# Turning the activations of a gated feed-forward by transposing DMAs

## The edit

The item's mask now multiplies the first product's bank directly. ScalarE rectifies the result into a float16 high half (`high`), and VectorE takes the low half (`low`), both in rows. One transposing DMA on SyncE's queue turns the pair, 128 x 1024 float16, into a ring of four turned tiles (`aT`). The last item is still turned by TensorE. The count's state is doubled at each step instead of kept, so that it is 1 only at the first peak, and the multiplication with the comparison's result is left out. The stores of the results stand between the transposes in the same queue.

```diff
     def sync(sp):
-        for s in range(ST):
+        def store(s):
             sp.wait_ge(result_ready, s + 1)
             sp.dma_start(out[s * P:(s + 1) * P, :], result[:, s % 2, :]).then_inc(result_stored[s % 2], 16)
+        for u in range(LAST):
+            sp.wait_ge(low_done, u + 1)
+            if u >= TURNS:
+                sp.wait_ge(w2_done, u - TURNS + 1)
+            sp.dma_start_transpose(aT[:, u % TURNS], act_pair[:, u % 2].rearrange("p i n -> p (i n)")).then_inc(turned[u % TURNS], 16)
+            if u % QT == QT - 2 and u >= QT:
+                store(u // QT - 1)
+        store(ST - 1)
...
-        pool.memset(goes_on[:], 1.0).then_inc(zeros_ready, 1)
+        pool.memset(goes_on[:], 2.0).then_inc(zeros_ready, 1)
...
-        def turned(u):
-            act.wait_ge(aT_filled, u + 1)
+        def high(u):
+            act.wait_ge(act_done, u + 1)
             if u >= 2:
-                act.wait_ge(w2_done, u - 1)
-            act.activation(aT_h[:, u % 2].rearrange("p f t -> p (f t)"), banks[:, 4 + u % 2, :], ACT.Copy
-                           ).then_inc(aT_hi_done, 1)
+                act.wait_ge(turned[(u - 2) % TURNS], 16 * ((u - 2) // TURNS + 1))
+            act.activation(act_pair[:, u % 2, 0], act_f[:, u % 2, :], ACT.Relu).then_inc(high_done, 1)
...
-        def turned(u):
+        def low(u):
-            dve.wait_ge(aT_hi_done, u + 1)
-            dve.tensor_tensor(aT_l[:, u % 2].rearrange("p f t -> p (f t)"), banks[:, 4 + u % 2, :],
-                              aT_h[:, u % 2].rearrange("p f t -> p (f t)"), ALU.subtract).then_inc(aT_lo_done, 1)
+            dve.wait_ge(high_done, u + 1)
+            dve.scalar_tensor_tensor(act_pair[:, u % 2, 1], act_f[:, u % 2, :], 0.0, act_pair[:, u % 2, 0],
+                                     ALU.max, ALU.subtract).then_inc(low_done, 1)
...
             dve.wait_ge(mid_filled, u + 1)
-            dve.scalar_tensor_tensor(relu[:, par, :], banks[:, 2 + par, :], 0.0, is_peak[:, par, :],
-                                     ALU.max, ALU.mult).then_inc(relu_done, 1)
-            turned(u - 1)
+            low(u - 1)
             dve.wait_ge(count_done, u + 1)
-            dve.wait_ge(relu_done, u + 1)
-            if u >= 2:
-                dve.wait_ge(aT_filled, u - 1)
-            dve.scalar_tensor_tensor(act_f[:, par, :], count[:, par, :], 1.0, relu[:, par, :],
+            dve.scalar_tensor_tensor(act_f[:, par, :], count[:, par, :], 1.0, banks[:, 2 + par, :],
                                      ALU.is_equal, ALU.mult).then_inc(act_done, 1)
...
         def second(u):
-            pe.wait_ge(aT_lo_done, u + 1)
+            if u == LAST:
+                pe.wait_ge(last_low, 1)
+            else:
+                pe.wait_ge(turned[u % TURNS], 16 * (u // TURNS + 1))
...
             item(u)
-            turn_back(u - 1)
             second(u - 2)
...
-        turn_back(ITEMS - 1)
+        turn_last()
         second(ITEMS - 2)
         second(ITEMS - 1)
```

More of the change, by code:

```diff
@@ L1106, in ffn @@
     AT_XT, AT_LR, PREPS = 0, 1, 2
-    PREP_BANK, Y_BANK = 7, 6
+    PREP_BANK, Y_BANK, TURN_BANK = 7, 6, 4
+    TURNS, LAST = 4, ITEMS - 1
     DEN_BANK = [0, 1, 3, 5]
@@ L1130, in ffn @@
     count = carve(arena, AT_PROBS[0, 1] + 4096, (2, N), F32)
-    relu = carve(arena, AT_PROBS[1, 0], (2, N), F32)
+    act_pair = carve(arena, AT_PROBS[1, 0], (2, 2, N), F16)
     act_f = carve(arena, AT_PROBS[1, 0] + 4096, (2, N), F32)
-    aT_h = carve(arena, AT_PROBS[1, 1], (2, RT, P), F16)
-    aT_l = carve(arena, AT_PROBS[1, 1] + 2048, (2, RT, P), F16)
-    result = carve(arena, AT_PROBS[1, 1] + 4096, (2, D), F32)
+    aT = carve(arena, AT_PROBS[1, 1], (TURNS, 2 * RT, P), F16)
+    result = carve(arena, AT_SUMS[0] + 4096, (2, D), F32)
     b2_f = carve(arena, AT_SUMS[0], (D,), F32)
@@ L1158, in ffn @@
     mid_filled = sem("mid_filled")
-    aT_filled = sem("aT_filled")
     w2_done = sem("w2_done")
@@ L1163, in ffn @@
     count_done = sem("count_done")
-    relu_done = sem("relu_done")
     act_done = sem("act_done")
-    aT_hi_done = sem("aT_hi_done")
-    aT_lo_done = sem("aT_lo_done")
+    high_done = sem("high_done")
+    low_done = sem("low_done")
+    turned = [sem(f"turned{i}") for i in range(TURNS)]
+    last_turned = sem("last_turned")
+    last_high = sem("last_high")
+    last_low = sem("last_low")
     result_ready = sem("result_ready")
@@ L1211, in lr_hi, with high_last @@
             act.activation(lr_h[:, s * P:(s + 1) * P], banks[:, PREP_BANK, 0:P], ACT.Copy).then_inc(prep_hi, 1)
-        def turned(u):
-            if u < 0:
-                return
-            act.wait_ge(aT_filled, u + 1)
+        def high(u):
+            act.wait_ge(act_done, u + 1)
             if u >= 2:
-                act.wait_ge(w2_done, u - 1)
-            act.activation(aT_h[:, u % 2].rearrange("p f t -> p (f t)"), banks[:, 4 + u % 2, :], ACT.Copy
-                           ).then_inc(aT_hi_done, 1)
+                act.wait_ge(turned[(u - 2) % TURNS], 16 * ((u - 2) // TURNS + 1))
+            act.activation(act_pair[:, u % 2, 0], act_f[:, u % 2, :], ACT.Relu).then_inc(high_done, 1)
+        def high_last():
+            act.wait_ge(last_turned, 1)
+            act.wait_ge(w2_done, LAST - TURNS + 1)
+            act.activation(aT[:, LAST % TURNS, 0:RT].rearrange("p f t -> p (f t)"), banks[:, TURN_BANK, :], ACT.Relu
+                           ).then_inc(last_high, 1)
         root(0)
@@ L1229, in scalar @@
             s, q = divmod(u, QT)
-            turned(u - 1)
+            if u > 0:
+                high(u - 1)
             if s + 1 < ST:
@@ L1237, in scalar @@
                     lr_hi(s + 1)
-        turned(ITEMS - 1)
+        high_last()
     def vector(dve):
@@ L1277, in lr_lo, with low_last @@
                               ALU.subtract).then_inc(prep_free, 1)
-        def turned(u):
+        def low(u):
             if u < 0:
                 return
-            dve.wait_ge(aT_hi_done, u + 1)
-            dve.tensor_tensor(aT_l[:, u % 2].rearrange("p f t -> p (f t)"), banks[:, 4 + u % 2, :],
-                              aT_h[:, u % 2].rearrange("p f t -> p (f t)"), ALU.subtract).then_inc(aT_lo_done, 1)
+            dve.wait_ge(high_done, u + 1)
+            dve.scalar_tensor_tensor(act_pair[:, u % 2, 1], act_f[:, u % 2, :], 0.0, act_pair[:, u % 2, 0],
+                                     ALU.max, ALU.subtract).then_inc(low_done, 1)
+        def low_last():
+            dve.wait_ge(last_high, 1)
+            dve.scalar_tensor_tensor(aT[:, LAST % TURNS, RT:].rearrange("p f t -> p (f t)"), banks[:, TURN_BANK, :], 0.0,
+                                     aT[:, LAST % TURNS, 0:RT].rearrange("p f t -> p (f t)"), ALU.max, ALU.subtract
+                                     ).then_inc(last_low, 1)
         def finish(u):
@@ L1348, in vector @@
                     lr_lo(s + 1)
-        turned(ITEMS - 1)
+        low_last()
         for u in range(ITEMS - 3, ITEMS):
@@ L1392, in first @@
                 if u >= 2:
-                    pe.wait_ge(relu_done, u - 1)
+                    pe.wait_ge(act_done, u - 1)
                 pair_product(pe, banks[:, 2 + u % 2, :], lambda k: (xT_h[:, k, rows], xT_l[:, k, rows]),
@@ L1415, in item, with turn_last @@
                 first()
[L1417 to L1423, removed]
+        def turn_last():
+            pe.wait_ge(act_done, LAST + 1)
             for a in range(RT):
-                last = pe.transpose(banks[:, 4 + u % 2, a * P:(a + 1) * P], act_f[:, u % 2, a * P:(a + 1) * P], ident[:])
-            last.then_inc(aT_filled, 1)
+                last = pe.transpose(banks[:, TURN_BANK, a * P:(a + 1) * P], act_f[:, LAST % 2, a * P:(a + 1) * P], ident[:])
+            last.then_inc(last_turned, 1)
         def second(u):
@@ L1431, in second @@
             s, q = divmod(u, QT)
-            pe.wait_ge(aT_lo_done, u + 1)
+            if u == LAST:
+                pe.wait_ge(last_low, 1)
+            else:
+                pe.wait_ge(turned[u % TURNS], 16 * (u // TURNS + 1))
             if q == 0 and s > 0:
                 pe.wait_ge(result_ready, s)
-            pair_product(pe, banks[:, Y_BANK, :], lambda a: (aT_h[:, u % 2, a, :], aT_l[:, u % 2, a, :]),
+            pair_product(pe, banks[:, Y_BANK, :], lambda a: (aT[:, u % TURNS, a, :], aT[:, u % TURNS, RT + a, :]),
                          lambda a: (w2_h[:, q, a, :], w2_l[:, q, a, :]), range(RT),
```

## The program it belongs to

```python
lr = xf @ m1
mask_logits = jnp.einsum('bl,lxy->bxy', lr, m2) + mb
quant_mask = jnp.argmax(mask_logits, axis=-1)      # one of D2=64, for each of D1=32
w = w1p[j, quant_mask]
mid = jnp.einsum('ai,aji->aj', xf, w)
relu = jax.nn.relu(mid)
v = w2p[j, quant_mask]
res = jnp.einsum('ai,aij->aj', relu, v) + b2
```

## Baseline

| what | before |
|---|---|
| median of 3 runs | 441.17 us (439.83 to 441.84) |
| profiled execution | 437.68 us |
| span of its slowest core | 435.9 us (431.4 to 435.9 over the cores) |
| TensorE matmul busy | 406.0 us, 93% |
| VectorE busy | 350.0 us, 80% |
| ScalarE busy | 211.7 us, 49% |
| DMA, mean rate | 108 GB/s |

### One profiled run, no edit

One profiled execution on the slowest core, in us unless ns is written; L12 is line 12 of the kernel. 1 busy time (PEld: TensorE's weight loads), 2 busy tenths in 40 slices (PEclk: granted clock), 3 DMA queues, 4 the chain that ended last, 5 costly groups with the idle time before them and its releaser, 6 DMA issues.

```text
span 435.9 us, 6029 instructions; the slowest of 8 cores (431.4 to 435.9 us)
## 1 busy us (share of the span) xinstructions
PE 406.0 (93%) x2150; PEld 149.3 (34%) x2150; DVE 350.0 (80%) x682; ACT 211.7 (49%) x369; POOL 246.0 (56%) x127
## 2 busy tenths in 40 slices
PE   1989999999989999999999999999838999999996
PEld 0444343343332222222222222222323545555553
DVE  2567898899889889888888887767479879889872
ACT  4365333744258667766676767899700101101110
POOL 1074386999757989989899798986902001000000
PEclk9999999999999999999999999999968999999999
DMA  7979999989977600600023000460000000000000
GB/s 212 309 180 259 236 147 302 332 252 314 323 245 175 207 2 1 194 0 2 1 77 118 2 0 2 97 195 0 25 0 2 2 0 24 2 0 26 0 26 24
DMA packets 25422, 46.98 MB, mean 108 GB/s; under 512 B 4256, under 2 KB 14128, under 8 KB 25136
## 3 DMA queue, kind: packets, MB, share of 16 engines
q1 hardware_dynamic: 20784, 29.81, 26.0%
q0 software_dynamic: 4608, 16.78, 12.1%
HBM read 29.11 MB, written 9.44 MB: 88 GB/s over the span
## 4 chain that ended last, share of the span: by engine, by line
PE 68%; DVE 11%; SPq 8%; DMA 6%; ACT 4%; issue 2%; POOL 1%; ACTq 0%; DVEq 0%
PE banks L1049 13%; PE banks L1036 13%; PE banks L145 8%; PE banks L1012 8%; SPq L324 8%; PE banks L146 7%; PE banks L147 7%; DMA arena<-in_w 4%; PE banks L1055 3%; DVE banks L519 2%; DVE maxima L935 2%; PE banks L646 2%; PE banks L1425 2%; PE banks L628 2%; DMA arena<-in_ctxT 2%
## 5 line engine op out<-in xcount | busy, mean ns | idle before, releaser
L903 ACT ACTIVATE arena<-banks 128x512 f32<-128x512 f32 x256 | 134.6, 601 | 45.5 <-PE banks L1036 44.1
L935 DVE TENSOR_REDUCE maxima<-banks 128x1 f32<-128x512 f32 x144 | 93.4, 686 | 18.3 <-PE banks L1012 17.3
L1036 PE MATMUL banks<-Q_stack,K_stack 98*128 98x512 f16 x256 | 84.3, 382 | 1.8 <-DMA Q_stack<-shift 1.6
L519 DVE CUSTOM_DVE_ANT_0 banks<-banks,arena 128x512 f32<-128x512 f32 x112 | 74.0, 724 | 5.9 <-PE banks L677 5.8
L1049 PE MATMUL banks<-arena,V 128*32 128x512 f32 x512 | 69.0, 604 | 0.6 <-ACT arena L889 0.6
L854 POOL TENSOR_TENSOR arena<-arena 128x1536 f32<-128x1536 f32 (+1 forms) x16 | 50.8, 3177 | 18.5 <-ACT arena L903 18.5
L1012 PE MATMUL banks<-K_stack,Q_stack 97*128 97x512 f16 x144 | 55.1, 383 | 1.6 <-DVE maxima L935 0.6
L953 DVE TENSOR_TENSOR banks<-banks,arena 128x512 f32<-128x512 f32 (+1 forms) x59 | 48.3, 818 | 9.9 <-ACT arena L903 9.6
L1036 PEld LDWEIGHTS banks<-Q_stack,K_stack 98*128 98x128 f16 x256 | 22.6, 97 | 90.2 <-ACT arena L903 71.3
L859 POOL TENSOR_TENSOR arena<-arena 128x1536 f32<-128x1536 f32 (+1 forms) x16 | 50.9, 3181 | 2.3
L864 POOL TENSOR_TENSOR arena<-arena 128x1536 f32<-128x1536 f32 (+1 forms) x15 | 48.5, 3235 | 2.2
(11 more groups left out here) (137 smaller groups left out, 544.3 us busy)
## 6 DMA issues: line engine op xcount, KB each, us to landing
arena<-in_w POOLq DMA_DIRECT2D x16, 512.0 KB, 10.4
w_spilled<-arena POOLq DMA_DIRECT2D x16, 512.0 KB, 8.6
K_stack<-w_spilled SPq DMA_DIRECT2D x6, 1024.0 KB, 9.1
arena<-in_ctxT SPq DMA_DIRECT2D x8, 512.0 KB, 7.3
K_stack<-arena SPq DMA_DIRECT2D x32, 128.0 KB, 7.0
K_stack<-V SPq DMA_DIRECT2D x16, 128.0 KB, 6.9
arena<-w_spilled SPq DMA_DIRECT2D x2, 1024.0 KB, 13.7
arena<-in_WkT SPq DMA_DIRECT2D x2, 512.0 KB, 5.6
```

The source lines that it names most:

```text
L519: dve.tensor_tensor_reduce(out=bank, in0=bank, in1=mask_b[:, c * N:(c + 1) * N], scale=1.0, scalar=LOWEST, op0=ALU.add, op1=ALU.max, accum ...
L903: act.activation(probs[u % 2, jj][:, h, :], banks[:, score_bank(SCORES * u + q), :], ACT.Exp).then_inc(exp_done, 1)
L935: dve.tensor_reduce(maxima[:, g, column:column + 1], bank, AX_X, ALU.max).then_inc(slot_free, 1)
L1036: pe.matmul(banks[:, score_bank(n), :], K[0:ROWS, h, j // ST, g, j % ST * P:(j % ST + 1) * P], Q[0:ROWS, g, h, :], start=True, stop=True). ...
```

## Forecast, written ahead of the run

TensorE was taken to set the end of the feed-forward, where the change acts. The sum was 441.2 - 6.6 (transposes removed) + 3.4 (transfers exposed at start and end) = 438.0 us, range 433.5 to 452 us.

## Timing with the edit

Change in run time: -0.46%.

The changed kernel took 439.44 us (median of 20 runs) against 441.49 us for the kernel before (20 runs); the ratio is 0.9954, with a 95% interval of 0.994 to 0.9969. Timed again later (12 and 17 runs), where both kernels were faster, it took 435.46 against 435.85 us, ratio 0.9994 (0.9979 to 1.0009). So the change is worth something between nothing and half a per cent. The ratios are estimated from the fast runs alone, without the few in which the cores of one die or of both ran at a lower clock, and so differ a little from the quotient of the medians. A profiled execution is one execution: the one of before took 437.68 us, the one of after 440.64 us, and their spans must not be set against each other.

What follows compares the result with a forecast made beforehand.

Steps and rivals of the forecast that it cites:

- the band within 0.5%: Outcome for the whole kernel: time within 0.5% of the kernel before, chance 0.20; faster had 0.45, slower 0.35.
- TensorE loses 0.44 us an item, all of it on the path: In the feed-forward, 15 of 16 groups of transposes leave TensorE at 0.44 us each, 6.6 us less, wholly on the path.
- A transfer of about 4 us: Each transposing transfer in the feed-forward was estimated at 4 us, between bounds of 2.0 and 7.0 us from other transfers.
- The rival of 7 us: Transfers of 7 us make two items take 13.3 us instead of 11.2, kernel near 452 us; slower by over 0.5%: 0.35.
- Transfers hidden in the steady stretch, up to 4.9 us: In the feed-forward's steady stretch, TensorE's other work hides a transfer of up to 4.9 us, so none is lost.
- 1.7 us lost at the start: At the feed-forward's start the pipeline fills about as badly as at its end, leaving 1.7 us of the transfer exposed.
- 1.7 us lost at the end: At the feed-forward's end only 2.3 us hide item 14's transfer of 4 us, so 1.7 us are lost.
- VectorE's missing pass "brings nothing by itself": The rectifying pass, 0.67 us an item, leaves VectorE in the feed-forward without gain, since VectorE does not end the items.
- the 3.4 us for the ends: Exposed transfer time at the feed-forward's start and end, 1.7 us each, added to the sum as 3.4 us.

## Review

### Why the prediction was right, and which of its steps were not

The main cause of the measured outcome: turning by DMA does take the transposes off TensorE, 15 x 0.44 = 6.6 us, but TensorE then waits for the transfers wherever the pipeline is not full, and gives back more than that, 7 to 8 us; what remains of a gain comes from VectorE's shorter work. With the transfers put in alone, VectorE left as it was, the kernel took 441.00 us against 435.85 us before. With VectorE's shorter work alone and every transpose left on TensorE it took 433.95 us against 436.32 us, its feed-forward 100.7 us on average over the cores, where the whole change has 101.8 us and the kernel before 102.5 us. Both together took 435.46 us beside the run with the transfers alone, and 439.44 us against 441.49 us when the change was first timed. With all transfers running but the second products reading a fixed tile, so that TensorE waits for no transfer, the feed-forward took 94.3 us against 101.8 us with the change.

The forecast was 438.0 us, 3.2 us less than the 441.17 us known then, within a range of 433.5 to 452 us. The measured 439.44 us lies in the range, and the gain of 2.0 us has the forecast direction and is somewhat smaller; in the second timing it was 0.4 us, where an interval of 0.9979 to 1.0009 allows none. Both gains, 0.46% and 0.06%, lie in the band within 0.5%, which had a chance of 0.20. That the sum came near was in part luck: two of its steps were wrong in opposite ways. The losses below are taken against the kernel with every transpose on TensorE and VectorE's work already shorter, and count as the forecast does, with all 15 groups of transposes as saved.

- TensorE loses 0.44 us an item, all of it on the path: right. In the stretch without row changes, items follow each other every 5.61 us and no longer every 6.05 us.
- A transfer of about 4 us: the size was off to the good side. The landing took 3.1 us as a median and 4.9 us at most; the few of over 4.5 us were just hidden between row changes, where 4.9 us were to be had. The rival of 7 us did not come about.
- Transfers hidden in the steady stretch, up to 4.9 us: right between row changes, wrong at them. There VectorE's residual waits for the turn of the next tile's heads, which TensorE does only after a second product, so the low half and its transfer come late. Of the 13 groups of transposes that leave the stretch from the first to the fourteenth second product, 5.7 us, only 3.4 us came (82.8 to 79.4 us), which is 2.3 us lost. With that turn moved ahead of the second product, the stretch fell from 79.4 to 76.8 us.
- 1.7 us lost at the start, because 2.3 us of other work would hide the transfer there as at the end: this is the step that was mis-sized. The first second product ended 15.0 us after the first maximum, and 11.4 us with all items turned by TensorE, though that kernel turns two groups more by then; so 3.6 + 0.9 = 4.5 us were lost. On the slowest core of the first profile nothing hid the transfer: TensorE's last matmul before it ended at 340.4 us, the low half at 340.75 us, and the product began at 344.02 us. TensorE stood for 3.6 us, and most cores then ran eight to twelve of the next 12 matmuls at half the clock; in the first profile the cores that kept the full clock ended that product at 13.5 and 13.6 us, the others at 15.0 to 15.7 us. With only the first item turned by TensorE again, the kernel took 431.66 us against 436.32 us before. Part of the wait is VectorE's order: ScalarE had item 0's high half ready at 338.2 us, and the low half began only at 340.07 us, behind the comparison and count of item 1. An order that takes the low half first was not tried.
- 1.7 us lost at the end: 1.0 us (7.4 us against 6.4 us from the fourteenth second product to the end).
- VectorE's missing pass "brings nothing by itself": this step failed outright. VectorE is not what ends the items in the steady stretch, but it is at the start and the row changes, where TensorE stands waiting for it. Alone VectorE's shorter work was worth 1.8 us of the feed-forward; with the transfers, whose start the pass delays, 106.7 - 101.8 = 4.9 us.

In the sum's own terms: the 6.6 us saved stand, the 3.4 us for the ends became 4.5 + 2.3 + 1.0 = 7.8 us, and the nothing for VectorE became 1.8 us saved; together 0.6 us less. In the terms of the feed-forward's 102.5 us before, the change reads: start +2.3, middle -4.0, end +1.0, together -0.7 us. What stays open is why the first timing shows 2.0 us where the traces of the feed-forward show 0.5 to 0.7 us. The code ahead of it is the same in both kernels, yet in the profile of the first timing the change's feed-forward began at 330.5 us on average over the cores, and at 327.8 us when timed again, with nearly the same length (102.0 and 101.8 us); the second timing agrees with the traces.

The Trainium skill, page "VectorE: DVE Perf Modes", section "The three transpose paths", gives 1309 ns for the transpose of one 128x128 bf16 block by DMA. If the eight blocks of a pair went one after another at that price, 10.5 us would be the estimate. The trace does not agree with such a sum: 3.1 us from issue to landing for all eight float16 blocks.

### What to carry to other kernels

When work leaves the engine that sets the end for a slower path beside it, the gain is the count of what leaves only where the pipeline is full: work out each place where it is not (the first item, changes of stage, the last item), and leave the work on the engine there. Turning just the first item by TensorE was worth 4.5 us here. An engine with idle time on average may still be what ends the waits at exactly those places, so a pass less on it is to be priced from the waits of those places, and its order is to be looked through for work that waits behind the newly waiting engine.

### What the runs showed of the hardware

- The clock after the wait was not the same on cores that did the same. All waited about 3.6 us for the first transfer; in the first profile of the change, cores 1 and 5 then kept a granted clock of 1.00 and the others fell to the lower level for eight to twelve matmuls, core 0 to 0.50 for its whole first second product. When it was timed again, seven of eight fell. In the kernel before, core 7 alone fell at the start, for seven matmuls after a wait of 2.2 us. Where TensorE had no such wait, with the first item turned by it or with second products that read a fixed tile, at most one matmul on any core was spaced as at half speed.
- The Trainium skill, page "TensorE: Matmul & The Clock Gate", part 1, says that the slow level is the default and that activity releases it; core 0's return to 1.00 after its 12 matmuls agrees, and core 1, with the same wait, shows that a wait of this length does not always cost it.
- Transposing DMAs and plain stores share a queue here, and the median of the stores' landing (3.1 us in place of 2.0 us) hides two cases. The first three of a core's 256 KB stores are issued 1.3 to 1.5 us behind a transfer and landed after 2.3 to 4.6 us; the last, with no transfer ahead of it, landed after 2.0 to 2.1 us. All four took 2.0 to 2.2 us in the kernel before and with all items turned by TensorE.
- A few transfers landed late, after 4.6 to 5.0 us, always those of the third, seventh or eleventh item: 85 of 712 in the six profiles with transfers. In each of the 85 a 16 KB packet of a queue that loads instructions began 2.4 to 2.9 us after the issue. Other transfers with such a packet stayed near 3.1 us, so it is not shown that the packet is the cause, nor what decides.
